# Rows of a mixture of experts written by two engines, three split up products in the shared expert, and row tiles loaded earlier

### What is the reference?

```python
x = x + attn(layernorm(x))
xf = layernorm(x).reshape(-1, 256)                     # 8192 tokens
scores = sigmoid(xf @ gate_w.T)
_, sel = top_k(scores + expert_bias, 2)
top = take_along_axis(scores, sel, 1)
order = argsort(sel.reshape(-1), stable=True)          # 16384 rows by expert
routed = xf[order // 2] * top.reshape(-1)[order][:, None]
out_r = silu(routed @ w1[e].T) * (routed @ w3[e].T) @ w2[e].T     # e: the row's expert
shared = silu(xf @ sw1.T) * (xf @ sw3.T) @ sw2.T
out = x + shared.at[order // 2].add(out_r * top.reshape(-1)[order][:, None])
```

### What was edited?

The shared expert's up weights and inputs are split into a high and a low float32r part, and its up products become three products each. ScalarE makes the high parts, VectorE the low ones (over `big` itself). 15 units of rows are now written in the gate stage, and the other 17 in blocks 0 to 8, two per block, one by VectorE and one by ScalarE. The ring holds 5 units. SyncE reads a tile's row number ahead of the wait for its place, and the loads of the first 8 tiles are issued in the front, before the last block's store. The diff, cut:

```diff
-HELD = 6
+HELD = 5
-GATE_ROWS = (2, 2, 1, 2, 1, 2, 1, 2)
-BLOCK_ROWS = (2, 1, 2, 1, 2, 1, 2, 1, 2, 1, 2, 1, 1, 0, 0, 0)
+GATE_ROWS = (2, 2, 2, 2, 2, 2, 2, 1)
+NGATE = sum(GATE_ROWS)
+BLOCK_ROWS = (2, 2, 2, 2, 2, 2, 2, 2, 1, 0, 0, 0, 0, 0, 0, 0)
+BY_ACT = [v < NGATE or (v - NGATE) % 2 for v in range(NUNIT)]
...
+        def first_tiles():
+            bases = [sp.value_load(T.base[0:1, t:t + 1], min_val=0, max_val=NE * PITCH + (NE - 1) * P) for t in range(RING)]
+            sp.wait_ge(padded, 16 * NE)
+            for q in range(HELD):
+                sp.wait_ge(scattered[q], 16 * 2 * UNIT * len(range(q, NUNIT, HELD)))
+            settle(sp, T.passed)
+            for t in range(RING):
+                sp.dma_start(T.rows[:, t, :], sorted_dram[bass.ds(bases[t], P), :]).then_inc(T.rows_in[t], 16)
         for i in range(NBLK):
+            if i == NBLK - 1:
+                sp.wait_ge(tiled, 1)
+                first_tiles()
             store(i)
...
+        def input_high(i):                             # ScalarE
+            after(act, up_full, 4 * (i - 1))
+            act.activation(x_hi[:, i % 2], big[:, i * KB:(i + 1) * KB, :], ACT.Copy).then_inc(x_high, 1)
...
+        act.wait_ge(w_in, 32)                          # after evac(1), in the gate stage
+        act.activation(w13_hi[:], w13_raw[:], ACT.Copy).then_inc(s_w_high, 1)
...
+        input_high(0)
         for i in range(NBLK):
+            if i + 1 < NBLK:
+                input_high(i + 1)
             silu(i, 0)
             silu(i, 1)
+            for v in range(*unit_range(i)):
+                if BY_ACT[v]:
+                    token_rows(v)
...
             for w in range(2):                         # TensorE, product(i, m)
                 for k in range(KB):
-                    mm = pe.matmul(up[:, m, w, :], w13[:, k, w * HID + m * P:w * HID + (m + 1) * P], big[:, i * KB + k, :],
-                                   start=(k == 0), stop=(k == KB - 1))
+                    xk = (x_hi[:, i % 2, k, :], x_lo[:, i * KB + k, :])
+                    for a, b in PASSES:
+                        mm = pe.matmul(up[:, m, w, :], w13[a][:, k, w * HID + m * P:w * HID + (m + 1) * P], xk[b],
+                                       start=((a, b, k) == (*PASSES[0], 0)), stop=((a, b, k) == (*PASSES[-1], KB - 1)))
...
+        def input_low(i):                              # VectorE
+            dve.wait_ge(x_high, i + 1)
+            dve.tensor_tensor(x_lo[:, i * KB:(i + 1) * KB, :], big[:, i * KB:(i + 1) * KB, :], x_hi[:, i % 2], ALU.subtract).then_inc(x_low, 1)
+
+        def token_rows(v):                             # VectorE
+            q = v % HELD
+            after(dve, scattered[q], 16 * 2 * UNIT * (v // HELD))
+            ts = slice(v * UNIT, (v + 1) * UNIT)
+            dve.tensor_copy(rows[:, q, :, :, D].bitcast(I32), dest[:, ts])
+            dve.tensor_copy(rows[:, q, :, :, D + 1], weight[:, ts])
+            for tt in range(UNIT):
+                t = v * UNIT + tt
+                for k in range(2):
+                    ins = dve.tensor_scalar(rows[:, q, tt, k, 0:D], x[:, t, :], mean[:, t:t + 1], r[:, t, k:k + 1], ALU.subtract, ALU.mult)
+            ins.then_inc(rows_by_dve, 1)
...
+            if i == 1:                                 # VectorE, gate stage
+                dve.wait_ge(s_w_high, 1)
+                dve.tensor_tensor(w13_lo[:], w13_raw[:], w13_hi[:], ALU.subtract).then_inc(s_w_low, 1)
+        input_low(0)
         for i in range(NBLK):
+            if i + 1 < NBLK:
+                input_low(i + 1)
             gated(i, 0)
             if i:
                 add(i - 1)
             gated(i, 1)
+            for v in range(*unit_range(i)):
+                if not BY_ACT[v]:
+                    token_rows(v)
...
         def load(t):                                   # SyncE, experts
             k = t.ring
-            if t.c >= RING:
-                sp.wait_ge(sent[k], t.uses(16))
-                sp.sem_inc(done, 1)
+            base = sp.value_load(T.base[0:1, t.c:t.c + 1], min_val=0, max_val=NE * PITCH + (NE - 1) * P)
+            sp.wait_ge(sent[k], t.uses(16))
+            sp.sem_inc(done, 1)
             settle(sp, T.passed)
-            base = sp.value_load(T.base[0:1, t.c:t.c + 1], min_val=0, max_val=NE * PITCH + (NE - 1) * P)
             sp.dma_start(rows[:, k, :], sorted_dram[bass.ds(base, P), :]).then_inc(rows_in[k], 16)
...
-            if t:
+            if t and t.c >= RING:
                 load(t)
```

More of the change, by code:

```diff
@@ L865, with unit_range, rows_done @@
 NUNIT = NT // UNIT
-HELD = 6
-GATE_ROWS = (2, 2, 1, 2, 1, 2, 1, 2)
-BLOCK_ROWS = (2, 1, 2, 1, 2, 1, 2, 1, 2, 1, 2, 1, 1, 0, 0, 0)
+HELD = 5
[3 more added lines that the diff above has]
+BY_ACT = [v < NGATE or (v - NGATE) % 2 for v in range(NUNIT)]
+def unit_range(i):
+    at = NGATE + sum(BLOCK_ROWS[:i])
+    return at, at + BLOCK_ROWS[i]
+def rows_done(eng, by_act, by_dve, v):
+    eng.wait_ge(by_act, sum(bool(a) for a in BY_ACT[:v + 1]))
+    if not all(BY_ACT[:v + 1]):
+        eng.wait_ge(by_dve, sum(not a for a in BY_ACT[:v + 1]))
 WEIGHT_LAG = 3
@@ L898, in front @@
     score = sb("gate_score", [P, 2, PAIR, NE])
+    hi_at = -(-nc.sbuf_base // 32) * 32
     xn = sb("g_xn_sb", [P, 2, BLK, D])
-    rows = sb("rows", [P, HELD, UNIT, 2, ROW])
-    w13 = sb("sw13", [P, KB, 2 * HID])
+    rows = T.rows[:].rearrange("p (q t c) d -> p q t c d", q=HELD, t=UNIT)
+    w13_at = -(-nc.sbuf_base // 32) * 32
+    w13_raw = sb("sw13", [P, KB, 2 * HID])
+    w13_hi = sb("sw13_hi", [P, KB, 2 * HID], F32R)
+    w13_lo = nc.alloc_sbuf_tensor_at("sw13_lo", [P, KB, 2 * HID], F32R, offset=w13_at)
+    w13 = (w13_hi, w13_lo)
+    x_hi = nc.alloc_sbuf_tensor_at("s_x_hi", [P, 2, KB, S], F32R, offset=hi_at)
+    x_lo = nc.alloc_sbuf_tensor_at("s_x_lo", [P, NBLK * KB, S], F32R, offset=T.big_at)
     w2 = sb("sw2", [P, KB, D])
@@ L928, in front @@
     carry = sb("carry", [P, NE])
-    end_i = sb("end_i", [P, NE], I32)
     tiles = sb("tiles", [P, NE])
-    tiles_i = sb("tiles_i", [P, NE], I32)
     first = sb("first", [P, 2, NE + NE])
@@ L934, in front @@
     jt_i = sb("jt_i", [1, ST_TILES], I32)
-    past = xn[0:1].rearrange("p u a d -> p (u a d)")[:, 0:ST_TILES * NE].rearrange("p (t e) -> p t e", e=NE)
-    et = sb("et", [1, ST_TILES])
-    bt = sb("bt", [1, ST_TILES])
+    past_b = sb("past", [1, ST_TILES, NE], BF16)
+    past = past_b[:]
+    et = jt_i[:].bitcast(F32)
+    bt = gs[0:1, 0:ST_TILES]
     four = ctx.enter_context(nc.psum_tensor("four", [P, 2, KB, S], F32))
@@ L953, in front @@
     consts, ca, cast, c = sem("g_consts"), sem("g_const_a"), sem("g_cast"), sem("route")
-    tabled = sem("tabled")
+    tabled, tiled = sem("tabled"), sem("tiled")
     w_in = sem("s_w_in")
     stored = [sem(f"stored{k}") for k in range(ROUND)]
-    rows_ready = sem("rows_ready")
+    rows_ready, rows_by_dve = sem("rows_ready"), sem("rows_by_dve")
     scattered = [sem(f"scattered{k}") for k in range(HELD)]
@@ L960, in front @@
     w_high, w_low = sem("ew_high"), sem("ew_low")
+    s_w_high, s_w_low, x_high, x_low = sem("s_w_high"), sem("s_w_low"), sem("s_x_high"), sem("s_x_low")
     T.ew = [nc.alloc_sbuf_tensor_at(n, [P, PIECES, KB * S], F32R, offset=at)
@@ L981, in _ @@
         sp.dma_start(sorted_dram[NE * PITCH:NE * PITCH + NE * P, :].rearrange("(k p) d -> p k d", p=P), zero[:]).then_inc(z_in, 16)
-        sp.dma_start(w13[:], sw13_dram.rearrange("(k p) n -> p k n", p=P)).then_inc(w_in, 16)
+        sp.dma_start(w13_raw[:], sw13_dram.rearrange("(k p) n -> p k n", p=P)).then_inc(w_in, 16)
         sp.dma_start(w2[:], sw2_dram.rearrange("(k p) n -> p k n", p=P)).then_inc(w_in, 16)
@@ L995, in weights @@
         def weights(k):
-            sp.wait_ge(rows_ready, BLK // UNIT * (k + 1))
+            rows_done(sp, rows_ready, rows_by_dve, BLK // UNIT * (k + 1) - 1)
             sp.wait_ge(sum_ready, 2 * (k + 1))
@@ L1002, in pad @@
         def pad(e):
-            at = sp.value_load(end_i[0:1, e:e + 1], min_val=0, max_val=(NE - 1) * PITCH + NT * P)
+            at = sp.value_load(pitch_i[0:1, e:e + 1], min_val=0, max_val=(NE - 1) * PITCH + NT * P)
             sp.dma_start(sorted_dram[bass.ds(at, P), :], zero[:, e, :]).then_inc(padded, 16)
+        def first_tiles():
[6 more added lines that the diff above has]
+                sp.dma_start(T.rows[:, t, :], sorted_dram[bass.ds(bases[t], P), :]).then_inc(T.rows_in[t], 16)
         for i in range(NBLK):
+            if i == NBLK - 1:
+                sp.wait_ge(tiled, 1)
+                first_tiles()
             store(i)
@@ L1045, in _ @@
                 pool.wait_ge(routed, v // (PAIR // UNIT) + 1)
-            pool.wait_ge(rows_ready, v + 1)
+            rows_done(pool, rows_ready, rows_by_dve, v)
             settle(pool, T.passed)
@@ L1119, in _ @@
                 evac(i + 2)
+        input_high(0)
         for i in range(NBLK):
+            if i + 1 < NBLK:
+                input_high(i + 1)
             silu(i, 0)
-            if BLOCK_ROWS[i] > 1:
```

(44 more changed lines are left out.)

### What does the profiler show before the change?

The page is one execution under the profiler, slowest core; times in us unless marked ns, Lnnn a source line. Parts: engine busy times, 40 slices in busy tenths (PEclk is TensorE's granted clock), DMA queues, the critical chain, the costliest instruction groups (busy, mean ns, idle before and its releaser), DMA issues. The chain is left out here.

```text
span 1507.7 us, 30613 instructions
## 1 busy us (share of the span) xinstructions
PE 1340.5 (89%) x9368; PEld 925.3 (61%) x9368; DVE 946.1 (63%) x2610; ACT 827.4 (55%) x1768; POOL 587.0 (39%) x735
## 2 busy tenths in 40 slices
PE   3689999999999999999998756999979999999987
PEld 3345566656665566556555345556558888888876
DVE  6797888788877778777777488443324433444332
ACT  2356666666666656666666456554315544555443
POOL 1123322332233323332332236765305655555545
PEclk9699999999999999999999975899989999999998
DMA  8111111222212111221121042475425666666655
GB/s 278 63 59 64 65 64 64 65 66 67 67 63 70 66 63 66 68 69 64 58 69 49 2 150 90 159 204 177 154 70 92 104 94 95 104 99 95 101 82 74
DMA packets 135531, 134.71 MB, mean 89 GB/s; under 512 B 24016, under 2 KB 129232, under 8 KB 135376
## 3 DMA queue, kind: packets, MB, share of 16 engines
q1 hardware_dynamic: 109648, 98.02, 21.3%
q0 software_dynamic: 25728, 34.75, 13.7%
HBM read 34.49 MB, written 47.33 MB: 54 GB/s over the span
## 5 line engine op out<-in xcount | busy, mean ns | idle before, releaser
L418 ACT ACTIVATE PR<-logit 128x512 f32<-128x512 f32 x640 | 370.2, 604 | 299.8 <-PE logit L566 297.1
L671 DVE CUSTOM_DVE_ANT_0 score<-score,causal 128x384 f32<-128x384 f32 (+1 forms) x512 | 312.5, 639 | 127.1 <-PE score L542 125.0
L351 POOL TENSOR_SCALAR_AFFINE_SELECT PR<-PR 128x640 f32<-128x640 f32 (+2 forms) x384 | 173.0, 483 | 404.4 <-ACT PR L418 404.4
L1563 POOL DMA_INDIRECT out<-e_y,e_rows x136 | 211.0, 1551 | 206.4 <-ACT e_y L1531 173.9
L566 PE MATMUL logit<-QS,KS 98*128 98x256 bf16 (+3 forms) x1024 | 236.4, 301 | 59.3 <-ACT PR L418 36.0
L542 PE MATMUL score<-KS,QS 96*128 96x128 bf16 (+3 forms) x1024 | 274.0, 308 | 13.9 <-DMA KS<-part 7.3
L1466 PE MATMUL e_pu<-ew_hi,e_xT 128*128 x544 | 197.3, 404 | 0.0
L1551 DVE TENSOR_TENSOR e_h<-e_gate,e_pu 128x256 f32<-128x256 f32 x136 | 57.2, 421 | 205.9 <-ACT e_gate L1536 202.8
L566 PEld LDWEIGHTS logit<-QS,KS 98*128 98x128 bf16 x1024 | 87.8, 98 | 128.6 <-ACT PR L418 72.0
L1051 POOL DMA_INDIRECT sorted_rows<-rows,slot x128 | 124.0, 969 | 85.7 <-issue 43.6
L579 PE MATMUL opsum<-PR,V_sb 128*17 128x512 f32 (+3 forms) x2048 | 153.6, 441 | 1.4 <-issue 1.4
(11 more groups left out here) (154 smaller groups left out, 2285.4 us busy)
## 6 DMA issues: line engine op xcount, KB each, us to landing
QS<-part SPq DMA_DIRECT2D x384, 64.0 KB, 2.6
KS<-part SPq DMA_DIRECT2D x384, 64.0 KB, 2.6
e_rows<-sorted_rows SPq DMA_DIRECT2D x136, 129.0 KB, 2.5
out<-sums SPq DMA_DIRECT2D x16, 512.0 KB, 3.2
x_sb<-x SPq DMA_DIRECT2D x3, 2048.0 KB, 18.5
x_sb<-ew SPq DMA_DIRECT2D x12, 512.0 KB, 5.0
out<-e_y,e_rows POOLq DMA_INDIRECT x136, 3.8
x_sb<-x SPq DMA_DIRECT2D x4, 512.0 KB, 5.5
```

The costliest lines, as they stand in the source:

```text
L351: pool.affine_select(out=v, in_=v, compare_op=ALU.is_ge, fill=0.0, base=0, pattern=([[0, v.shape[1]]] if k < 2 else []) + [[1, P]], channe ...
L418: act.activation(PR[:, g % 2, k // 5, k % 5, :], logit[:, n % 2, :], ACT.Exp).then_inc(logit_free, 1)
L671: dve.tensor_tensor_reduce(out=score[:, n % 3, 0:cols], in0=score[:, n % 3, 0:cols], in1=causal[:, S - cols:S], scale=1.0, scalar=2 * MASK ...
L1563: pool.indirect_dma_start(out=out_dram[:, :], out_offset=bass.IndirectOffsetOnAxis(ap=rows[:, k, D:D + 1].bitcast(U32), axis=0), in_=y[:, ...
```

### What were the times without the change?

| what | before |
|---|---|
| median of 3 runs (lowest to highest) | 1515.5 us (1504.78 to 1517.39) |
| the profiled execution | 1509.43 us, span 1507.7 us |
| busy share PE / DVE / ACT / POOL | 89% / 63% / 55% / 39% |
| PE busy, 990 to 1090 us (shared expert) | 100%, clock 1.00 |
| PE busy, 1110 to 1130 us (into the experts) | 11.69 of 20 us, clock 0.74 |
| PE idle before the experts' first transposition | 7.11 us, released by the rows' DMA |
| first 8 loads of row tiles, issued from 1118.99 us | 8.55 us together |
| PE busy, 1350 to 1450 us (experts) | 91.21 of 100 us, clock 0.98 |

### Did it help?

Run time went down by 1.6%.

The kernel after took 1484.85 us (median of 4 runs, 1481.6 to 1490.77), against 1511.91 us for the kernel before (median of 4 runs); the ratio on record is 0.9839, 95% interval 0.9804 to 0.9874 (the two medians alone give 0.982). The profiled execution took 1486.44 us, with a span of 1484.5 us.

The account below looks back on a forecast made before the run. TensorE never rests in the shared expert, but GpSimd's scatters (10.1 us a block) would hold it; waits for rows stop it in the experts. -11 + 1.5 - 2.5 - 6 = -18, some 5 more for clock: 1515.5 to 1493 us, range 1478 to 1508.

Parts of the forecast that it names:

- the shared expert: Shared expert's 16 blocks: split up products save 21 us, some 10 lost to waits for scatters, so 11 us gained.
- the pause before the experts: Before the experts: loading the first tiles in the front shortens the 7.1 us pause by 2 to 3 us.
- the clock in the experts: Experts: some 5 us more gained if fewer pauses drop the clock.
- the gate stage: Gate stage: making the low part of the weights on VectorE costs about 1.5 us.
- this mechanism: Ends of experts: row number loaded before the wait takes about 0.6 us out of the chain, some ten places, 6 us.
- The split up products: Shared expert: 24 products at 0.23 us spacing take 5.7 us instead of 7.03, 1.3 us less per block, 21 us.
- The step that failed: Shared expert: VectorE's row scalings coincide with GpSimd standing 2.26 us; four more per block may cost GpSimd 1.2 us each time.

### Why was the prediction right, and where it was not?

The prediction, 1493 us with a range of 1478 to 1508 and 0.70 for faster by over 1%, held: 1484.85 us. It added up 23 us (11 from the shared expert, 2.5 from the pause before the experts, 6 and some 5 for the clock in the experts, less 1.5 in the gate stage); the spans of the two traces differ by 23.2 and the medians by 27.1. How near the first is to the sum is luck: the shared expert gave 9.7 us (2.9 - 12.6) and the gate stage cost 1.6, both about as forecast, but the pause before the experts grew by 1.3, and the experts gave 16.1.

**The main cause is one instruction moved by a line.** In the experts SyncE now reads a tile's row number before it waits for the ring's place, not behind. That alone, in the kernel before, took the time from 1510.72 to 1494.92 us and the experts from 386.7 to 369.6; put back alone in the kernel after, the kernel took 1498.01 against 1484.85 us; with the number read twice behind the wait it took 1505.15. GpSimd holds each expert's first tile until the tiles of the expert before have landed, and the chain from that late scatter over the freed place to the next loaded tile is what TensorE waits for there: 8.34 us before, 6.56 after, and its pauses fell from 16.1 to 6.4 us in all.

The prediction found this mechanism and put 6 us on it, with some 5 more for the clock; the experts gave 16.1. It mis-sized the term by taking 0.6 us of reading times ten places. TensorE waited so at six ends of experts. At one of them, the same expert's start in both traces, the reading took 0.83 us (1.12 from landed scatter to issued load before, 0.29 after). Another 0.94 us came from the load itself (3.40 us before, 2.46 after): at four of six such ends of the kernel before, more of the packets of GpSimd's scatters ran among its own (123 to 143 against 25 to 58 at the other two). The clock's share, some 5 us in the prediction, hangs on few pauses: a tile took 4.15 us after a pause of 2.22 us, at a granted clock of 0.59, 2.60 after one of 0.41, at 1.00, and 2.54 undisturbed. Four pauses of the kernel before, of 2.22 us and longer, lost 1.4 to 1.6 us each that way; the kernel after has one. Length alone doesn't decide it: with only the reading moved, a tile behind a pause of 2.88 us took 2.63.

The Trainium skill's "DMA: Bandwidth & Descriptors", under "Latency and other measured facts", puts a floor of about 600 ns on such a register load. The trace doesn't bear out a floor: the 136 loads of the kernel before took 0.26 to 0.66 us, half of them 0.27 or less, and the measurement decides. Those that TensorE waited for at the ends of experts took 0.49 to 0.60 us, near the page's figure.

**The split up products gave what the prediction forecast, and half of the loss came by other ways.** It forecast 1.3 us a block, 21 us, of which some 10 would be lost to GpSimd's scatters, and 1.5 us in the gate stage. A block went from 10.32 to 9.00 us. Plain products put back cost 12.6 us by the times and 8 to 12 by the traces. The blocks do run into the scatters: ScalarE waited 15.0 us for places in the ring (0.3 with plain products), and TensorE paused 3.6 us, with a granted clock of 0.51 in the 6 us that followed; first to last down products fell by 12.6 us where undisturbed blocks would have given some 19. Another 5.0 us went to a start that the prediction had not seen, of which the split's first products won 2.2 back: the first product now waits 4.9 us for the first low part on VectorE.

**The step that failed is which of VectorE's work holds GpSimd up.** The prediction read 2.26 us of GpSimd standing beside eight of VectorE's scalings as their doing. ScalarE was writing that unit's rows in the same 2 us, as its timeline in the kernel before has it, and GpSimd had to wait for them:

```profile
930.36 2.06 ACT L1088 ACTIVATE rows<-x_sb,nb,r 128x256 f32<-128x256 f32 x4
```

They were written at 932.42, and the scatter began at 933.22, 0.80 us later; at nine other stops of the kernel before the scatter began 0.80 or 0.81 us after the rows were written, with no scaling of VectorE beside it. In the timeline of the kernel after, VectorE's four scalings and the scatter that follows:

```profile
1014.30 1.37 DVE L1350 TENSOR_SCALAR rows<-x_sb,mean,r 128x256 f32<-128x256 f32 x4
1015.45 1.05 POOL L1086 DMA_INDIRECT sorted_rows<-rows,slot  x1 [0.30 <-issue]
```

The scatter took 1.05 us, against 0.96 for others. With every row written by ScalarE the kernel took 1485.87 us, the same as after: that VectorE writes half of the rows neither gains nor costs anything that these runs can tell.

VectorE does hold GpSimd up, but with the low parts that the split needs. The 128 scatters took 124.0 us before, 134.2 after, 131.5 without VectorE's rows and 125.6 with plain up products. In the kernel after eight of them took 1.6 to 3.3 us, and each ran for 0.97 us or more beside a long instruction of VectorE that reads two inputs from SBUF, the core's working memory, seven beside subtractions of low parts and one beside a comparison; the 106 that ran beside neither took 1.2 us at most. The Trainium skill's "GPSIMD Engine Reference", under "Specifications", says that GpSimd shares its SBUF interfaces with VectorE and that VectorE's instructions with two SBUF inputs contend there. The trace agrees, by the scatters just named; no run took only the subtractions away.

**First tiles loaded in the front lengthened the pause they were to shorten.** The prediction took 2 to 3 us off the 7.1 us before the experts; it became 8.4. SyncE reads eight numbers and issues eight loads ahead of the last store, which so left at 1110.20 us although its last sum was done at 1106.3, and the front ends when that store lands. With the loads two blocks earlier the pause was 4.26 us, 2.9 less than before: the saving was rightly sized, and the place in SyncE's queue was wrong. Starting tiles were not what the experts lacked: from the first transposition to the eighth they took the same time either way (16.77 and 16.67 us).

What stays open: why at four ends of experts the load met GpSimd's scatters in the kernel before (3.4 us from issue to transposition), and at none in the kernel after with the number read behind the wait (2.6 to 2.7); 5.8 us of the experts' time go with that.

### What carries over to other kernels?

Where an engine sleeps on a semaphore and then computes an address from memory, the reading belongs ahead of the wait; look for it in the chain that a rare stall runs through, not in the average tile. A saving in such a chain counts more than its own length when pauses also cost the clock. And a prefetch put into a queue ahead of the store that ends a stage delays that end.

### What did the runs show of the hardware?

- In the chain that binds where experts end, a register reading adds about 0.8 us between landed scatter and issued load, a second one about 0.5 (0.29, 1.11 to 1.16, 1.53 to 1.74 us). Each cost the experts about 10 us (370.6, 380.9, 390.9 us).
- A load of one tile, 129 KB, took 3.4 to 3.5 us from issue to the transposition that waits for it where 123 to 143 packets of GpSimd's scatters ran among its own, and 2.3 to 2.7 with 25 to 74 (kernel before, and kernel after with the number read behind the wait).
- The same idle engine can be read two ways: "issue" ahead of GpSimd's scatter was a wait for another engine's write, which ended 0.80 us before the scatter at ten such stops, nine of them with no scaling on VectorE.
- Four row scalings on VectorE (1.37 us) left a scatter at 1.05 us; two subtractions with two SBUF inputs each (1.23 and 1.22 us) made one of 2.00, where others took 0.96.
